# A GNN layer with eight Euler steps: the front part of the kernel is rewritten

## What was changed

- The adjacency comes as five tensors that are each contiguous: column 0 of the grid (4 blocks), the rest of row 0 (3 blocks), and shells 1 to 3; a shell lists its column first. The `matrices` load is issued behind shell 1, and x is two tensors.
- ScalarE makes the last block of each column of L and the whole row of each shell; VectorE makes the other blocks of the column. The row sums u of L come from the accumulator of the activation that writes L_hi.
- VectorE takes R's powers 1 to 4 out of PSUM and makes R's low parts. The powers up to 8 are computed ahead of the first transposes of L, with warm-up products between.
- FR stays in PSUM in two banks, where VectorE adds it into C; the transposes of x use other banks.
- G is a three-pass product of R with a matrix whose rows hold the bias (b_square); ScalarE applies the binomial factor on the way out. binom, b_binom and Rb are gone.
- The order of VectorE, ScalarE and TensorE in the front is changed with it.

```diff
-WARM_R, WARM_R2 = 6, 2
+FILL_R = (4, 4, 8, 8)
...
-    return [[(s, c) for c in range(s, t_count)] + [(r, s) for r in range(s + 1, t_count)] for s in range(t_count)]
-
...
+    return [[(r, s) for r in range(s, t_count)] + [(s, c) for c in range(s + 1, t_count)] for s in range(t_count)]
...
+        ps_fr = [ps_tp[0], ps_tp[1]]
+        ps_x0T = [ps_st[0], ps_st[1]]
...
-            for s in range(T):
+            sp.dma_start(adj_sb[:, 0:T, :], adj_column0).then_inc(shell_in[0], 16)
+            sp.dma_start(adj_sb[:, T:2 * T - 1, :], adj_row0).then_inc(row_in, 16)
+            for s in range(1, T):
                 lo, hi = shell_start[s], shell_start[s] + len(shells[s])
-                sp.dma_start(adj_sb[:, lo:hi, :], adj_blocks[:, lo:hi, :]).then_inc(shell_in[s], 16)
+                sp.dma_start(adj_sb[:, lo:hi, :], adj_shells[s]).then_inc(shell_in[s], 16)
+                if s == 1:
+                    sp.dma_start(mats[:], matrices).then_inc(mats_in, 16)
             for b in range(NB):
-                sp.dma_start(xs[:, b], x_rows[:, b]).then_inc(x_in[b], 16)
-            sp.dma_start(mats[:], matrices).then_inc(mats_in, 16)
+                sp.dma_start(xs[:, b], x_rows[b]).then_inc(x_in[b], 16)
...
-            for j in range(STEPS + 1):
-                ins = nc.gpsimd.memset(binom[:, j:j + 1], float(comb(STEPS, j)))
-            ins.then_inc(binom_set, 1)
...
-            def r_low(n):
-                pool.wait_ge(R_hi_set, n + 1)
-                four = slice(1 + 4 * n, 5 + 4 * n)
-                nc.gpsimd.tensor_tensor(R_lo[:, four, :], R[:, four, :], R_hi[:, four, :].bitcast(F32),
-                                        ALU.subtract).then_inc(R_lo_set, 1)
-
-
             for k in range(T):
                 pool.wait_ge(L_hi_set, k + 1)
                 nc.gpsimd.tensor_tensor(L_lo[:, k], L[:, k], L_hi[:, k].bitcast(F32), ALU.subtract).then_inc(L_lo_set, 1)
-                if k == 1:
-
-                    pool.wait_ge(F_hi_set, 1)
-                    nc.gpsimd.tensor_tensor(F_lo[:], fc_sb, F_hi[:].bitcast(F32), ALU.subtract).then_inc(F_lo_set, 1)
-                    r_low(0)
-
-            r_low(1)
-
-            pool.wait_ge(R_set, 4)
-            pool.wait_ge(b_binom_set, 1)
-            for odd in range(2):
-                first = 2 - odd
-                nc.gpsimd.tensor_tensor(Rb[:, odd], R[:, first:first + STEPS - 1:2, :],
-                                        b_binom[:, first:first + STEPS - 1:2].rearrange("p (j o) -> p j o", o=1)
-                                        .to_broadcast([P, GIANT, P]), ALU.mult).then_inc(Rb_set, 1)
-            for odd in range(2):
-                pool.wait_ge(Rb_hi_set, odd + 1)
-                nc.gpsimd.tensor_tensor(Rb_lo[:, odd], Rb[:, odd], Rb_hi[:, odd].bitcast(F32), ALU.subtract).then_inc(Rb_lo_set, 1)
+
+            pool.wait_ge(F_hi_set, 1)
+            nc.gpsimd.tensor_tensor(F_lo[:], fc_sb, F_hi[:].bitcast(F32), ALU.subtract).then_inc(F_lo_set, 1)
...
-            def powers_of_r(n, lo, hi):
-                act.wait_ge(R_done, n)
-                nc.scalar.activation(R[:, lo:hi + 1, :], ps_tp[1][:, 0:(hi + 1 - lo) * P], ACT.Copy).then_inc(R_set, 1)
+            nc.scalar.activation(unused[:, 1:2], ones[:], ACT.Sqrt)
...
-            def fr(n):
-                act.wait_ge(FR_done, n + 1)
-                nc.scalar.activation(FR[:, 1 + 4 * n:5 + 4 * n, :], ps_tp[1][:], ACT.Copy).then_inc(FR_set, 1)
-
-            def split_l(k):
-                act.wait_ge(L_set if k < T - 1 else L_T_set, k + 1)
-                nc.scalar.activation(L_hi[:, k], L[:, k], ACT.Copy).then_inc(L_hi_set, 1)
+            def l_column(s):
+
+                if s == 0:
+                    act.wait_ge(gate_set, 1)
+                act.wait_ge(shell_in[s], 16)
+                nc.scalar.activation(L[:, T - 1, s, :], adj_sb[:, shell_start[s] + T - 1 - s, :], ACT.Copy,
+                                     scale=gate[:, T - 1:T]).then_inc(L_col_set, 1)
+
+            def l_row(s):
+
+                at = shell_start[s] + T - s
+                if s == 0:
+                    act.wait_ge(row_in, 16)
+                nc.scalar.activation(L[:, s, s + 1:T, :], adj_sb[:, at:at + T - 1 - s, :], ACT.Copy,
+                                     scale=gate[:, s:s + 1]).then_inc(L_row_set, 1)
+
+            def l_high(k):
+                act.wait_ge(L_dve_set, k + 1)
+                if k < T - 1:
+                    act.wait_ge(L_row_set, k + 1)
+                elif k:
+                    act.wait_ge(L_col_set, k)
+                nc.scalar.activation(L_hi[:, k], L[:, k], ACT.Copy, accum_out=u_col[:, k:k + 1]).then_inc(L_hi_set, 1)
+
+            def lt_high(k):
                 act.wait_ge(LT_done, k + 1)
                 nc.scalar.activation(LT_hi[:, k, :], ps_st[k % 2][:], ACT.Copy).then_inc(LT_hi_set, 1)
...
-            def make_l0():
-
-                act.wait_ge(shell_in[0], 16)
-                act.wait_ge(gate_set, 1)
-                for r in range(T - 2, T):
-                    ins = nc.scalar.activation(L[:, r, 0, :], adj_sb[:, T + r - 1, :], ACT.Copy, scale=gate[:, r:r + 1])
-                ins.then_inc(L_act_set, 1)
...
-            powers_of_r(1, 1, 1)
-            make_l0()
-            powers_of_r(2, 2, 2)
-            split_l(0)
-            powers_of_r(3, 3, 4)
-            split_l(1)
-
-            nc.scalar.activation(unused[:, 1:2], ones[:], ACT.Sqrt)
+            r_high(0)
+            l_column(0)
+            l_row(0)
+            l_high(0)
+            lt_high(0)
+            l_column(1)
+            l_row(1)
+            l_high(1)
+            lt_high(1)
+            act.wait_ge(R_done, 4)
+            nc.scalar.activation(R[:, 5:9, :], ps_tp[1][:], ACT.Copy).then_inc(R_set, 1)
+            l_column(2)
+            l_row(2)
+            l_high(2)
+            r_high(1)
+            lt_high(2)
+            l_high(3)
             act.wait_ge(mats_in, 16)
             nc.scalar.activation(F_hi[:], fc_sb, ACT.Copy).then_inc(F_hi_set, 1)
-            r_high(0)
-            split_l(2)
             act.wait_ge(ln_chain, 5)
             nc.scalar.activation(std[:], var_eps[:], ACT.Sqrt).then_inc(std_set, 1)
-            powers_of_r(4, 5, 8)
-            r_high(1)
-            split_l(3)
-            fr(0)
+            lt_high(3)
             x0T_high(0)
             x0_high(0)
...
+            x0_high(1)
+            x0T_whole(1)
             l2_high(0)
-            x0T_whole(1)
-            x0_high(1)
-            for odd in range(2):
-                act.wait_ge(Rb_set, odd + 1)
-                nc.scalar.activation(Rb_hi[:, odd], Rb[:, odd], ACT.Copy).then_inc(Rb_hi_set, 1)
...
+            for n in range(2):
+                act.wait_ge(G_done, n + 1)
+                for j in range(1 + 4 * n, 5 + 4 * n):
+                    ins = nc.scalar.activation(G[:, j % 2, (j - 1) // 2, :], ps_st[n][:, (j - 1 - 4 * n) * P:(j - 4 * n) * P],
+                                               ACT.Copy, scale=float(comb(STEPS, j)))
+                ins.then_inc(G_set, 1)
             z_high(0)
-            for odd in range(2):
-                act.wait_ge(G_done, odd + 1)
-                nc.scalar.activation(G[:, odd], ps_st[odd][:], ACT.Copy).then_inc(G_set, 1)
-
-            act.wait_ge(L_T_set, T)
-            for k in range(T):
-                ins = nc.scalar.activation(q[:, k, 0], L[:, k], ACT.Copy, accum_out=u_col[:, k:k + 1])
-            ins.then_inc(u_set, 1)
+            act.wait_ge(C_set, 1)
+            nc.scalar.activation(C_hi[:, 0], C[:, 0], ACT.Copy).then_inc(C_hi_set, 1)
             z_high(1)
-            for odd in range(2):
-                act.wait_ge(C_set, odd + 1)
-                nc.scalar.activation(C_hi[:, odd], C[:, odd], ACT.Copy).then_inc(C_hi_set, 1)
+            act.wait_ge(C_set, 2)
...
-                    pe.wait_ge(FR_set, n)
+                    pe.wait_ge(R_set, 4)
                 pe.wait_ge(F_lo_set, 1)
                 pe.wait_ge(R_lo_set, n + 1)
                 four = slice(1 + 4 * n, 5 + 4 * n)
-                product(ps_tp[1][:], (F_hi[:], F_lo[:]), (R_hi[:, four, :], R_lo[:, four, :]), True, True).then_inc(FR_done, 1)
...
-                pe.wait_ge(L_T_set, k + 1)
-                pe.wait_ge(L_act_set, 1)
+                pe.wait_ge(L_dve_set, k + 1)
+                if k < T - 1:
+                    pe.wait_ge(L_col_set, k + 1)
+                if k:
+                    pe.wait_ge(L_row_set, k)
...
                 for t in range(T):
                     ins = nc.tensor.transpose(ps_x0T[b][:, t * P:(t + 1) * P], normed[:, b, t, :], ident[:])
                 ins.then_inc(x0T_done, 1)
@@ -429,19 +414,19 @@
                 pe.wait_ge(mats_in, 16)
                 pe.wait_ge(x0T_set, b + 1)
-                pe.wait_ge(FR_set, 2)
+                pe.wait_ge(FR_used, b + 1)
                 for t in range(T):
```

(208 more changed lines are left out.)

1 line of the change is left out of this document (removed).

## The computation

```python
h = relu(layernorm(x))                      # x: 16 x 512 x 128
x0 = h
h = h @ fc_in_w.T + fc_in_b                 # fc_in_w: 128 x 128
alph = sigmoid(alpha_train)[:, None]        # one value per node, 512 nodes
w_eff = w * clip(d, 0, 1) @ w.T             # 128 x 128
for _ in range(8):                          # dt = 1/8
    ax = adj @ h                            # adj: 512 x 512, the same for all batches
    h = h + dt * (alph * 0.5 * (ax - h) + h @ w_eff - h + x0)
return x + h
```

## Where the time went without the edit

| | |
|---|---|
| time, median of 2 runs | 78.34 us (78.03 to 78.65) |
| time of the profiled execution | 78.47 us |
| its span on the slowest core (of 74.1 to 76.7) | 76.7 us |
| TensorE matmul busy | 66.4 us (87%) |
| VectorE busy | 54.5 us (71%) |
| ScalarE busy | 30.4 us (40%) |
| GpSimd busy | 21.3 us (28%) |
| the chain that ended last, by engine | PE 64%, DVE 16%, DMA 10%, issue 3%, ACT 2% |

### Profiler output for the unedited kernel

The page is one execution under the profiler, slowest core; times in us unless marked ns, Lnnn a source line. Parts: engine busy times, 40 slices in busy tenths (PEclk is TensorE's granted clock), DMA queues, the critical chain, the costliest instruction groups (busy, mean ns, idle before and its releaser), DMA issues.

```text
span 76.7 us, 1132 instructions; the slowest of 8 cores (74.1 to 76.7 us)
## 1 busy us (share of the span) xinstructions
PE 66.4 (87%) x399; PEld 58.6 (76%) x399; DVE 54.5 (71%) x144; ACT 30.4 (40%) x65; POOL 21.3 (28%) x36
## 2 busy tenths in 40 slices
PE   4791089999994599999999999999999999999950
PEld 4590078888882478988889998887889999999940
DVE  1220278999999998899999999659777392392350
ACT  6210278961838028996995300012102251250000
POOL 5260035595089910092004200203303000000000
PEclk9999999999999857999999999999999999999999
DMA  0839970000000000000000000000000000000043
GB/s 6 52 84 149 366 289 13 0 0 0 0 4 0 0 9 0 0 0 0 4 0 0 0 9 0 0 0 0 0 0 0 0 0 9 0 0 0 0 169 104
DMA packets 1877, 2.43 MB, mean 32 GB/s; under 512 B 208, under 2 KB 1360, under 8 KB 1872
## 3 DMA queue, kind: packets, MB, share of 16 engines
q1 hardware_dynamic: 1872, 2.36, 12.0%
HBM read 1.84 MB, written 0.52 MB: 31 GB/s over the span
## 4 chain that ended last, share of the span: by engine, by line
PE 64%; DVE 16%; DMA 10%; issue 3%; ACT 2%; SPq 0%; DVEq 0%
PE ps_acc L352 12%; PE ps_acc L354 11%; PE ps_acc L353 11%; DMA adj_sb<-adj_blocks 10%; PE ps_tp L354 5%; PE ps_tp L352 5%; PE ps_tp L353 5%; DVE C L635 4%; PE ps_st L352 3%; DVE LT_lo L531 3%; PE ps_st L354 2%; PE ps_st L353 2%; PE ps_tp L434 2%; DVE stats L558 2%; DVE L L541 2%
## 5 line engine op out<-in xcount | busy, mean ns | idle before, releaser
L296 ACT ACTIVATE S_hi<-S 128x256 fp32r<-128x256 f32 x12 | 5.0, 418 | 20.2 <-DVE S L610 20.2
L352 PE MATMUL ps_acc<-S_hi,L2T_hi 128*128 128x256 f32 x32 | 9.0, 282 | 0.0
L354 PE MATMUL ps_acc<-S_hi,L2T_lo 128*128 128x256 f32 x32 | 9.0, 282 | 0.0
L353 PE MATMUL ps_acc<-S_lo,L2T_hi 128*128 128x256 f32 x32 | 9.0, 282 | 0.0
L208 POOL TENSOR_TENSOR L_lo<-L,L_hi 128x512 fp32r<-128x512 f32 x4 | 6.5, 1617 | 8.8 <-ACT L_hi L257 8.8
L531 DVE TENSOR_TENSOR S_lo<-S,S_hi 128x256 fp32r<-128x256 f32 (+1 forms) x14 | 7.2, 522 | 0.3 <-ACT S_hi L296 0.2
L635 DVE SCALAR_TENSOR_TENSOR C<-R,C 128x128 f32<-128x128 f32 x21 | 6.8, 371 | 0.1
L389 PE MATMUL ps_st<-ident,L 128*128 128x128 f32 x16 | 3.3, 346 | 3.9 <-ACT L L266 3.9
L233 POOL TENSOR_TENSOR xq<-q,xs 128x256 f32<-128x256 f32 x4 | 2.9, 736 | 12.8 <-DVE q L600 12.8
L389 PEld LDWEIGHTS ps_st<-ident,L 128*128 128x128 f32 x16 | 2.6, 181 | 4.7 <-DVE L L544 4.1
L353 PEld LDWEIGHTS ps_acc<-S_lo,L2T_hi 128*128 128x128 f32 x32 | 6.0, 189 | 0.0
(11 more groups left out here) (158 smaller groups left out, 189.0 us busy)
## 6 DMA issues: line engine op xcount, KB each, us to landing
xs<-x_rows SPq DMA_DIRECT2D x2, 256.0 KB, 6.9
out<-y SPq DMA_DIRECT2D x4, 128.0 KB, 1.9
adj_sb<-adj_blocks SPq DMA_DIRECT2D x1, 448.0 KB, 7.9
adj_sb<-adj_blocks SPq DMA_DIRECT2D x1, 320.0 KB, 8.3
adj_sb<-adj_blocks SPq DMA_DIRECT2D x1, 192.0 KB, 8.4
mats<-matrices SPq DMA_DIRECT2D x1, 128.0 KB, 6.9
cols<-columns SPq DMA_DIRECT2D x1, 67.0 KB, 2.5
adj_sb<-adj_blocks SPq DMA_DIRECT2D x1, 64.0 KB, 8.1
```

What stands on the lines that cost most here:

```text
L296: nc.scalar.activation(S_hi[(s + 1) % 2][:, t], S[:, t], ACT.Copy).then_inc(S_hi_set, 1)
L352: nc.tensor.matmul(o, a[0], b[0], start=start, stop=False)
L353: nc.tensor.matmul(o, a[0], b[1], start=False, stop=False)
L354: return nc.tensor.matmul(o, a[1], b[0], start=False, stop=stop)
```

## Forecast, written ahead of the run

TensorE was taken to set the time when it has operands, VectorE's and ScalarE's queues deciding when; 78.3 - 2.1 (idle) - 1.7 (clock) - 1.3 (moved passes) + 0.5 (bias products) = 73.7 us, range 71.5 to 76.4.

## Timing with the edit

New time over old: 0.969, so faster.

The kernel before took 78.24 us (median of 10, 77.85 to 79.42), the changed one 76.05 us (median of 11, 75.07 to 77.00). The difference of the medians is 2.2 us, and the ratio is 0.969, with a 95% interval of 0.964 to 0.974. A few executions were slow ones, with one die behind the other; the medians hold them, the ratio does not.

A forecast was written before the change was run, and what follows sets the result against it.

The forecast's parts named there:

- that TensorE's gain reaches the end: Whole kernel: VectorE has the same additions in all, so what TensorE gains should reach the end; no time of its own.
- The last low part stands ahead of the additions, so the 2.08 us of idle time go: Last low part of L's transpose, now ahead of normalizations and all but four additions: TensorE's 2.08 us idle time goes.
- FR and Rb leaving the other engines: FR and Rb leave ScalarE and GpSimd; counted within the removal of TensorE's 2.08 us idle time.
- The clock doesn't fall: 1.7 us: Stretch from 25.8 to 31.6 us, at clock 0.71 before: without the idle time no fall, 1.7 us gained.
- Squaring and high powers leave the L2 part: 1.3 us: R's squaring and three high-power passes move from the L2 part into the wait for the load; 1.3 us counted.
- G's extra passes: 0.5 us back: Bias products in G take three passes each, not two: 2 x 0.23 = 0.5 us lost.
- Behind the start of giant step 0, which it took for untouched: Late part of the kernel: the steps after 46 us were said to be untouched, with no gain counted.

## Looking back

### Why the prediction held, with half its gain missing

The forecast was 73.7 us with a range of 71.5 to 76.4; 76.05 us lies in it, near its slow end. It foresaw a gain of 4.6 us and 2.2 came. That the time lies in the range is owed in part to the width of the range: one term of the sum came out near nothing, one step (that TensorE's gain reaches the end) failed, and a gain behind giant step 0, not foreseen, made up for some of it.

**What brought the gain.** The main cause is that GpSimd no longer works beside VectorE in the stretch from 21 to 27 us. In the kernel before, GpSimd was busy without a break there (L's last low part, R's second low part, the two Rb products), and six additions of VectorE took 3.45 us, while six with GpSimd idle took 1.42. TensorE stood idle for 2.08 us for want of what came behind them, and on two of eight cores its clock then fell. With three GpSimd subtractions put back beside VectorE, which nothing waits for, the changed kernel took 78.69 us instead of 76.05: the whole gain was gone, TensorE waited 2.0 to 2.1 us on all eight cores, and on five the clock fell. The waits are whole instructions: three normalizations of 0.34 us took 1.3, and three GpSimd instructions of 1.26 us cost VectorE 2.9 us. The Trainium skill, "SBUF — State Buffer", section "Who interferes with whom", says that the two engines share a pair of ports, which a VectorE instruction needs if it has two inputs in SBUF or runs in a two-port mode, and that the one that comes second stands still until the other's instruction is through. The trace agrees, with 1.32 against 1.26 us.

The other parts of the change (who makes L's columns and rows, the order of the loads, where FR stays) were not undone one by one, so what each adds or costs is known only as far as the traces below show it.

**Step by step.**
- *The last low part stands ahead of the additions, so the 2.08 us of idle time go.* The idle time went, but the reason was misread. That order done alone in the kernel before made it slower, 79.09 against 78.34 us, since the normalizations then stood beside GpSimd and took 3.57 us for 1.1. With that order alone undone in the changed kernel (77.21 us) the idle time was only 0.51 us. The order pays 1.2 us in the changed kernel and costs 0.8 in the one before: it pays once GpSimd is out of the way. The forecast named FR and Rb leaving the other engines, and gave the effect no time of its own.
- *The clock doesn't fall: 1.7 us.* True of the core it was read from: behind 2.08 us of idle time its work up to the first S took 5.61 us, and behind 2.01 us it took 4.01 on a core that kept its clock, 1.6 us less. But in that trace only two of eight cores showed the fall at that place, and the next slowest, two cores that kept the clock there, ended at 76.2 us for its 76.7. So the term alone could shorten that execution by about 0.5 us (an estimate from the ends of the cores).
- *Squaring and high powers leave the L2 part: 1.3 us.* This term came to 0.1 us (the start of FR, 22.50 before, 22.42 after), and is the one most mis-sized: 1.2 us of it are missing. The work did leave the L2 part, but it went into a chain of its own ahead of L's first transposes: copy, high part, low part, three passes. That chain ended later than the load before (first transposes 10.53 against 9.96 us), though the new load was there in time: with L's first column put ahead of R's split, six cores began these transposes at 6.24 to 6.62 us. Two cores had them at 8.13 and 8.35 us in the kernel before and at 9.84 and 9.74 after; they reached giant step 0 no earlier. On six of eight cores the passes, or at least the transposes behind them, ran at half pace (0.43 us from one pass to the next, for 0.23 at full pace). With ten more warm-up products the kernel took 75.13 us; with L's first column ahead of R's split most cores were 1.5 us faster, the slowest not always (median 75.29).
- *G's extra passes: 0.5 us back.* Right: six passes from 33.66 to 35.04 us are 1.38 us, for 0.90 with four passes before.
- *What TensorE gains should reach the end.* It did not, and this is what cost most. At the end of L2 the slowest core was 4.0 us ahead, at Z 2.4. VectorE's queue had FR's eight additions and five more ahead of x's and L2's low parts, and TensorE waited 0.55 and 0.62 us and ran the first S late. With those put behind, the kernel took 74.87 us: 1.2 us of what was lost here.

The account by the two slowest cores: up to the end of L2 the forecast had 5.1 us (2.1, 1.7 and 1.3) and 4.0 came, about 2.3 for the idle time, 1.6 for the clock and 0.1 for the moved passes. Then 1.6 us were lost ahead of Z, which the forecast did not have, and 0.5 us in G, which it had. Behind the start of giant step 0, which it took for untouched, 0.7 us were won (36.3 against 37.0 us): 0.4 of them up to 56.7 us, where TensorE ran the same 96 passes without idle time in 16.96 us before and in 16.54 after. Why they ran faster stays open. That adds up to 2.6 us in the spans of these two traces, and to 2.2 in the medians.

### What to carry to other kernels

When short VectorE instructions on SBUF take four times their usual time, look at what GpSimd does in those microseconds before changing the order; here an order change alone only moved the waits to other instructions. Work moved into a wait for a load isn't free when it makes a chain of its own across engines: put the first tile's path ahead of it, and price passes at the pace that TensorE has there. With eight cores, the slowest counts: a fall of the clock that costs one core 1.6 us is worth no more than that core's distance to the next, 0.5 us here.

### What the runs showed of the hardware

- A GpSimd instruction of 128 x 512 with two inputs takes 1.26 us and can hold up a VectorE instruction for about as long, however small that is: the mean of 128 x 8 values took 1.16 us in the kernel before, with one of GpSimd's low parts running (16.95 to 18.27 us), and 0.32 us after, beside the end of a shorter one. Not every instruction is held up: the eight that gather the statistics took 0.27 us each in the kernel before, with GpSimd busy beside nearly all of them (from 15.19 us), and 0.28 us after. The instruction's line in the kernel before (duration in ns, min/median/max):

```profile
L678 DVE TENSOR_SCALAR mean<-halves x1: 1155/1155/1155, 17.2 to 17.2; 128x8 f32<-128x8 f32 x1
```

and in the changed kernel:

```profile
L690 DVE TENSOR_SCALAR mean<-halves x1: 320/320/320, 19.4 to 19.4; 128x8 f32<-128x8 f32 x1
```

- TensorE at half pace: 0.43 us for a pass of 512 columns, 0.23 at full pace. The Trainium skill, "TensorE: Matmul & The Clock Gate", Part 1, gives 426.7 and 215.7 ns for it; the trace agrees for the slow one and has the fast one 0.01 to 0.02 us longer. On the slowest core of the changed kernel the passes at 9.1 to 10.5 us were 0.43 to 0.56 us apart while the granted clock was given as 1.00: there the distance of the passes says more than the row of the clock.

```profile
core 7: us, PE busy (x) PEld busy (x) DVE busy (x) ACT busy (x) POOL busy (x), PEclk, DMA share, GB/s
...
10.00:11.00 1.00, 1.00 (x5) 0.70 (x5) 0.08 (x1) 0.38 (x2) 0.55 (x1) 1.00 0.09 28
```

- Whether a core was at half pace did not follow from its idle time alone. In the changed kernel cores 0 and 4 both ran the eight warm-up products ahead of the high powers at full pace (0.61 us). Core 0 then stood idle for 1.74 us and ran the high powers at half pace, core 4 for 1.92 us and ran them at full pace. Core 7, the slowest, was at half pace already ahead of its 1.14 us of idle time (1.06 us for the same eight products). Which other thing decides it was not tried.
